# Absorbed queries formed on 64-row halves of the array, half of them inside the first score slots, and one block for prologue and stream

**Trace summary.** One profiled execution on the slowest core, in us unless ns is written; L12 is line 12 of the kernel. 1 busy time (PEld: TensorE's weight loads), 2 busy tenths in 40 slices (PEclk: granted clock), 3 DMA queues, 4 the chain that ended last, 5 costly groups with the idle time before them and its releaser, 6 DMA issues. The chain is left out here.

```text
span 1564.2 us, 19703 instructions
## 1 busy us (share of the span) xinstructions
PE 1453.2 (93%) x6882; PEld 1159.9 (74%) x6882; DVE 1084.7 (69%) x1541; ACT 728.0 (47%) x1256; POOL 348.0 (22%) x317
## 2 busy tenths in 40 slices
PE   4989999999999999999999999999999988887458
PEld 4877888888888888888888888888888866665333
DVE  6534767676767676777677766767676767794976
ACT  3433444444444444444444444444444344664645
POOL 3320212121212121222121212121212122241520
PEclk9999999999999999999999999999999998999658
DMA  4762333233324333342334233414341333785000
GB/s 167 214 205 91 108 125 105 78 125 108 112 72 131 118 98 100 119 130 93 111 122 138 85 114 112 152 65 130 117 141 48 114 138 99 276 270 126 0 1 27
DMA packets 144690, 183.30 MB, mean 117 GB/s; under 512 B 11448, under 2 KB 81592, under 8 KB 144592
## 3 DMA queue, kind: packets, MB, share of 16 engines
q1 hardware_dynamic: 141904, 179.42, 35.1%
q0 software_dynamic: 2688, 2.62, 1.0%
HBM read 147.92 MB, written 36.70 MB: 118 GB/s over the span
## 5 line engine op out<-in xcount | busy, mean ns | idle before, releaser
L609 DVE TENSOR_TENSOR p_lo<-scores,p_hi 128x512 fp32r<-128x512 f32 (+1 forms) x208 | 272.1, 1308 | 275.4 <-ACT p_hi L550 275.4
L682 POOL TENSOR_TENSOR acc<-scores,acc 128x512 f32<-128x512 f32 (+1 forms) x176 | 229.4, 1303 | 794.1 <-ACT scores L543 794.0
L98 PE MATMUL psum<-p_hi,nat_hi 128*128 128x512 f32 (+1 forms) x832 | 337.7, 406 | 11.6 <-DVE p_lo L609 10.0
L543 ACT ACTIVATE scores<-scores 128x512 f32<-128x512 f32 (+1 forms) x208 | 131.3, 631 | 454.4 <-DVE scores L602 454.3
L98 PE MATMUL psum<-aq_hi,ct_hi 128*128 128x512 f32 (+1 forms) x832 | 329.3, 396 | 0.0
L100 PE MATMUL psum<-p_hi,nat_lo 128*128 128x512 f32 (+1 forms) x832 | 327.3, 393 | 0.0
L99 PE MATMUL psum<-p_lo,nat_hi 128*128 128x512 f32 (+1 forms) x832 | 326.3, 392 | 0.0
L100 PE MATMUL psum<-aq_hi,ct_lo 128*128 128x512 f32 (+1 forms) x832 | 325.8, 392 | 0.0
L99 PE MATMUL psum<-aq_lo,ct_hi 128*128 128x512 f32 (+1 forms) x832 | 325.2, 391 | 0.0
L98 PEld LDWEIGHTS psum<-p_hi,nat_hi 128*128 128x128 f32 (+1 forms) x832 | 157.8, 190 | 45.9 <-DVE p_lo L609 14.6
L100 PEld LDWEIGHTS psum<-p_hi,nat_lo 128*128 128x128 f32 (+1 forms) x832 | 157.3, 189 | 34.5
(11 more groups left out here) (201 smaller groups left out, 1482.8 us busy)
## 6 DMA issues: line engine op xcount, KB each, us to landing
nat_raw<-in_ctx SPq DMA_DIRECT2D x192, 256.0 KB
rawt<-in_ctx SPq DMA_DIRECT2D x96, 256.0 KB
aq_raw<-in_L_ffn_w SPq DMA_DIRECT2D x64, 256.0 KB, 3.3
ctx_sums<-ostage SPq DMA_DIRECT2D x16, 1024.0 KB, 6.4
sums_raw<-ctx_sums SPq DMA_DIRECT2D x32, 512.0 KB, 7.2
absorbed_q<-stage SPq DMA_DIRECT2D x32, 448.0 KB, 4.3
aq_raw<-absorbed_q SPq DMA_DIRECT2D x56, 256.0 KB, 3.1
w_quantised<-w_out SPq DMA_DIRECT2D x32, 128.0 KB, 3.0
```

The lines of the kernel that those rows point to most:

```text
L98: mm(out, wh, xh, start=first, stop=False)
L543: act.activation(scores[0:r, n % SCORES, :], scores[0:r, n % SCORES, :], ACT.Exp).then_inc(s_exp, 1)
L609: dve.tensor_tensor(p_lo[0:r, n % PTILES, :], scores[0:r, n % SCORES, :], p_hi[0:r, n % PTILES, :], ALU.subtract).then_inc(s_plo, 1)
L682: pool.tensor_tensor(acc[0:r, u % 2, :], scores[0:r, n % SCORES, :], before, ALU.add).then_inc(s_sum, 1)
```

**Old kernel.**

| | before |
|---|---|
| median of 3 runs | 1570.5 us (1565.8 to 1571.09) |
| the profiled execution's own time, its span | 1566.15 us, 1564.2 us |
| TensorE products (PE) | 1453.2 us busy, 93% |
| VectorE (DVE) | 1084.7 us, 69% |
| ScalarE (ACT) | 728.0 us, 47% |
| GpSimd (POOL) | 348.0 us, 22% |

**Computes.**

```python
xn = _layernorm(x, ln_gamma, ln_beta)                 # of an already normalised x
q = (xn @ w_q).reshape(B, SQ, 16, 64)                 # w_q (512, 1024)
k, v = jnp.split(context @ w_kv, 2, axis=-1)          # w_kv (512, 2048), heads of 64
scores = jnp.einsum('bqhd,bkhd->bhqk', q * 64 ** -0.5, k)
out = jnp.einsum('bhqk,bkhd->bqhd', jax.nn.softmax(scores), v).reshape(B, SQ, 1024) @ w_out + b_out
x = x + out * jnp.tanh(gate[0])
# then a causal self-attention of 16 heads on bf16 operands, and a feed-forward with quantised operands
```

**Patch.** The prologue has no block of its own: its parts run at the head of each engine's program in the stream's block. The zero-padded q is gone; a product of an absorbed query reads the 64 rows of its head from q and from the key weight, the two heads of a pair are issued in turn, and they write different banks of PSUM. Steps 0 to 15 (eight heads) are made in the prologue, steps 16 to 31 two at a time in eight of the first score slots. Four of the eight transposes of the key weight go ahead of q. x is loaded and measured tile by tile, gamma and beta are applied after x is transposed, by a column each instead of a row. The ring of staged results has 8 places instead of 4, and the DRAM copy is laid out by step, so that a step stores rows of 3584 bytes.

```diff
-            "absorbed": nc.dram_tensor("absorbed_q", (NB - 1, P, C, HQ), F32).ap(),
+            "absorbed": nc.dram_tensor("absorbed_q", (J, C, P, (NB - 1) * 2 * SQ), F32).ap(),
...
-        prologue(nc, A, sem, mem, M, banks, dram)
-        attention(nc, A, sem, mem, M, banks, dram)
+        attention(nc, A, sem, mem, M, banks, dram, prologue(nc, A, sem, mem, M, banks, dram))
...
-    RING = 4
+    RING = 8
+    G = J * C
+    HALF_J = J // 2
+    FIRST = HALF_J * C
...
-                for c in range(C):
-                    n = j * C + c
-                    for e in range(2):
-                        if n >= 2:
-                            pe.wait_ge(s_stage[e], n - 1)
-                        w = slice(c * P, (c + 1) * P)
-                        split3(pe.matmul, banks[(2 * n + e) % 4], wk_hi[:, j, w], wk_lo[:, j, w],
-                               q_hi[:, j % 2, e, :], q_lo[:, j % 2, e, :], True, True).then_inc(s_ab, 1)
...
+    def absorb(pe, n):
+        j, c = n // C, n % C
+        pe.wait_ge(s_q_lo, j + 1)
+        pe.wait_ge(s_wt_lo, j + 1)
+        w = slice(c * P, (c + 1) * P)
+        rows = [slice(DH * e, DH * (e + 1)) for e in range(2)]
+        for e in range(2):
+            if n >= 2:
+                pe.wait_ge(s_stage[e], n - 1)
+            pe.matmul(absorbed_bank(n, e), wk_hi(j)[rows[e], w], q_hi(j)[rows[e], :], start=True, stop=False)
+        for e in range(2):
+            pe.matmul(absorbed_bank(n, e), wk_hi(j)[rows[e], w], q_lo(j)[rows[e], :], start=False, stop=False)
+        for e in range(2):
+            pe.matmul(absorbed_bank(n, e), wk_lo(j)[rows[e], w], q_hi(j)[rows[e], :], start=False, stop=True).then_inc(s_ab[e], 1)
+
+    def pro_pe(pe):
+        pe.wait_ge(s_id, 1)
+        for t in range(RT):
+            pe.wait_ge(s_xn, t + 1)
+            for c in range(C):
+                pe.transpose(banks[c][:, t * P:(t + 1) * P], x[:, t, c * P:(c + 1) * P], ident[:, :]).then_inc(s_xt, 1)
+        for j in range(HALF_J):
+            wk_t(pe, j)
+        pe.wait_ge(s_xt_lo, C)
+        q_t(pe, 0)
+        q_t(pe, 1)
+        for j in range(HALF_J):
+            for c in range(C):
+                absorb(pe, C * j + c)
+            for use in fronts_after(j):
+                (wk_t if use[0] == "k" else q_t)(pe, use[1])
+        pe.wait_ge(s_q_lo, J)
+        pe.wait_ge(s_wt_lo, J)
...
+    PER_SLOT = 2
+    VISITS = range(-AHEAD + 1, -AHEAD + 1 + (G - FIRST) // PER_SLOT)
+
+    def late(g):
+
+        v = g - VISITS.start
+        return range(FIRST + PER_SLOT * v, FIRST + PER_SLOT * (v + 1)) if g in VISITS else ()
...
@@ -769,6 +850,8 @@
             t_scores(pe, n)
         if turned(n + 2):
             t_tr(pe, ctx_tile(n + 2))
+        for m in pro["late"](g):
+            pro["absorb"](pe, m)
...
+        for m in pro["late"](g):
+            pro["staged"](act, m, 0)
...
+        for m in pro["late"](g):
+            pro["staged"](dve, m, 1)
```

More of the change, by code:

```diff
@@ L163, in build @@
                 ("ct_hi", [P, KT, C, P], F32R), ("ct_lo", [P, KT, C, P], F32R),
+                ("mx", [P, HALF], F32), ("mb", [P, HALF], F32),
+                ("aq_raw", [P, 2, HALF], F32),
                 ("scores", [P, SCORES, HALF], F32),
@@ L175, in build @@
         M["chain"], M["norms"] = Chain(sem("chain")), 0
-        M["s_var"], M["s_std"], M["s_x"] = sem("variance_ready"), sem("sqrt_ready"), sem("x_loaded")
+        M["s_var"], M["s_std"], M["s_x"] = sem("variance_ready"), sem("sqrt_ready"), [sem(f"x_tile_loaded{t}") for t in range(RT)]
         M["s_ht"], M["s_htc"] = sem("h_transposed"), [sem("ht_even_ready"), sem("ht_odd_ready")]
@@ L234, in prologue @@
-    stage = mem.put("stage", [P, RING, NB, 2, SQ], F32, at=max(end, mem.next))
+    RING = 8
+    G = J * C
+    HALF_J = J // 2
+    FIRST = HALF_J * C
+    HW = INNER // 2
+    base = mem.offset["ct_hi"]
+    (x, xt_hi, xt_lo), at = mem.run(base, (
+        ("x_pro", [P, RT, D], F32), ("xt_hi", [P, C, ROWS], F32R), ("xt_lo", [P, C, ROWS], F32R)))
+    (xt, wq_hi, wq_raw, qa_hi, qa_lo, wk_raw_b), end = mem.run(mem.offset["ct_lo"], (
+        ("xt_affine", [P, C, ROWS], F32), ("wq_hi", [P, 2, C, HW], F32R), ("wq_raw", [P, 2, C, HW], F32),
+        ("q_first_hi", [P, HALF_J, ROWS], F32R), ("q_first_lo", [P, HALF_J, ROWS], F32R),
+        ("wk_raw_second", [P, C, HW], F32)))
@@ new lines, in prologue @@
+    wq_lo = mem.put("wq_lo", [P, 2, C, HW], F32R, at=mem.offset["wq_raw"])
+    (qb_hi, qb_lo, wkb_hi, wkb_lo), end = mem.run(max(end, mem.offset["p_hi"]), (
+        ("q_second_hi", [P, HALF_J, ROWS], F32R), ("q_second_lo", [P, HALF_J, ROWS], F32R),
+        ("wk_second_hi", [P, HALF_J, D], F32R), ("wk_second_lo", [P, HALF_J, D], F32R)))
+    assert end <= mem.offset["ostage"]
+    stage = mem.put("stage", [P, RING, NB, 2, SQ], F32, at=mem.offset["ostage"])
+    half_bytes = C * HALF * 4
+    wka_hi = mem.put("wk_first_hi", [P, HALF_J, D], F32R, at=mem.offset["aq_hi"] + half_bytes)
@@ L235, in prologue @@
+    wka_lo = mem.put("wk_first_lo", [P, HALF_J, D], F32R, at=mem.offset["aq_lo"] + half_bytes)
+    wk_raw_a = mem.put("wk_raw_first", [P, C, HW], F32, at=mem.offset["ostage"] + (RING - 2) * NB * 2 * SQ * 4)
+    gb = M["gb"]
     ident, ident_bf, mv, std, rawt = (M[n] for n in ("ident", "ident_bf", "mv", "std", "rawt"))
-    s_x, s_g, s_b, s_w = M["s_x"], sem("gamma_loaded"), sem("beta_loaded"), sem("wq_then_wk_loaded")
+    s_x, s_gb = M["s_x"], [sem("gamma_loaded"), sem("beta_loaded")]
+    s_wq_in, s_wk_in = [[sem(f"{w}_{h}_half_loaded") for h in ("first", "second")] for w in ("wq", "wk")]
@@ L244, in prologue @@
     s_q, s_q_hi, s_q_lo = sem("q_done"), sem("q_hi_ready"), sem("q_lo_ready")
     s_wt, s_wt_hi, s_wt_lo = sem("wk_transposed"), sem("wk_hi_ready"), sem("wk_lo_ready")
-    s_ab, s_stage = sem("absorbed_done"), [sem("first_head_staged"), sem("second_head_staged")]
-    s_st = M["s_stage_st"] = [sem(f"stage_stored{i}") for i in range(RING)]
-    s_b0 = sem("batch_0_split_step")
+    s_ab, s_stage = [sem("first_head_absorbed"), sem("second_head_absorbed")], [sem("first_head_staged"), sem("second_head_staged")]
@@ new lines, in prologue @@
+    s_st = M["s_stage_st"] = [sem(f"stage_stored_then_sums_loaded{i}") for i in range(RING)]
+    s_b0 = M["s_b0"] = sem("batch_0_split_step")
+    q_hi = lambda j: (qa_hi, qb_hi)[j // HALF_J][:, j % HALF_J, :]
+    q_lo = lambda j: (qa_lo, qb_lo)[j // HALF_J][:, j % HALF_J, :]
+    wk_hi = lambda j: (wka_hi, wkb_hi)[j // HALF_J][:, j % HALF_J, :]
+    wk_lo = lambda j: (wka_lo, wkb_lo)[j // HALF_J][:, j % HALF_J, :]
+    FRONT = {("q", 0): 0, ("q", 1): 1, ("k", 4): 2, ("q", 2): 3, ("k", 5): 4, ("q", 3): 5, ("k", 6): 6,
+             ("q", 4): 7, ("k", 7): 8, ("q", 5): 9, ("q", 6): 10, ("q", 7): 11}
@@ new lines, in prologue, with q_bank, wk_bank, absorbed_bank @@
+    AT = {use: what for what, use in FRONT.items()}
+    def q_bank(j):
+        return banks[FRONT["q", j] % 4]
+    def wk_bank(j):
+        return banks[FRONT["k", j] % 4 if j >= HALF_J else 4 + j]
+    def absorbed_bank(n, e):
+        return banks[4 + (2 * n + e) % 4]
+    def load_inputs(sp):
+        col = lambda a: a.rearrange("(c p) -> p c", p=P)
+        for t in range(RT):
+            sp.dma_start(x[:, t, :], dram["x"][:, t, :]).then_inc(s_x[t], 16)
+        wq_dram = A["L0_xattn_w_q"].rearrange("(c p) n -> p c n", p=P)
+        wk_dram = A["L0_xattn_w_kv"].rearrange("(c p) n -> p c n", p=P)
+        sp.dma_start(wq_raw[:, 0, :, :], wq_dram[:, :, 0:HW]).then_inc(s_wq_in[0], 16)
+        sp.dma_start(wk_raw_a[:, :, :], wk_dram[:, :, 0:HW]).then_inc(s_wk_in[0], 16)
+        sp.dma_start(gb[:, 0, :], col(A["L0_xattn_ln_gamma"]), allow_slow_non_contiguous=True).then_inc(s_gb[0], 16)
+        sp.dma_start(gb[:, 1, :], col(A["L0_xattn_ln_beta"]), allow_slow_non_contiguous=True).then_inc(s_gb[1], 16)
+        for k in range(RAWT):
+            sp.dma_start(rawt[0:kr(k), k, :], A["ctx_1024"][0, k * P:k * P + kr(k), :]).then_inc(M["s_rawt"][k], 16)
+        sp.dma_start(wk_raw_b[:, :, :], wk_dram[:, :, HW:INNER]).then_inc(s_wk_in[1], 16)
+        sp.dma_start(wq_raw[:, 1, :, :], wq_dram[:, :, HW:INNER]).then_inc(s_wq_in[1], 16)
@@ new lines, in store_absorbed, with identities @@
+    def store_absorbed(sp, n):
+        for s in s_stage:
+            sp.wait_ge(s, n + 1)
+        sp.dma_start(dram["absorbed"][n // C, n % C, :, :],
+                     stage[:, n % RING, 1:NB, :, :].rearrange("p b h q -> p (b h q)")).then_inc(s_st[n % RING], 16)
+    def identities(pool):
+        for i, one in enumerate((ident, ident_bf)):
+            pool.memset(one[:, :], 0.0).then_inc(s_id0, 1)
+            pool.wait_ge(s_id0, i + 1)
+            pool.affine_select(out=one[:, :], in_=one[:, :], compare_op=ALU.not_equal, fill=1.0, base=0,
+                               pattern=[[-1, P]], channel_multiplier=1).then_inc(s_id, 1)
@@ new lines, in wq_low, with split_batch_0 @@
+    def wq_low(pool, i):
+        h, c = i // C, i % C
```

(171 more changed lines are left out.)

169 lines of the change are left out of this document (3 added, 166 removed).

**Effect.** The kernel now needs 1.4% less time.

The changed kernel takes 1545.72 us (median of 4 runs, 1544.77 to 1548.86) against 1569.62 us before: a ratio of 0.9855, 95% interval 0.9832 to 0.9878, or 22.8 us less by the ratio. The profiled execution took 1548.86 us, the longest of the four.

The account below looks back on a forecast made before the run. The prediction took TensorE to bound the kernel. Savings of 26.6 us (halves, border, transposes) less 7 us of losses (copies, q's low parts, changes and start) gave about -20 us: 1550 us, range 1542 to 1560.

Parts of the forecast that it names:

- TensorE bounds the kernel: Prologue and stream: TensorE almost never waits, so what is taken from it in the first 100 us comes off the end.
- row groups overlap: Self-attention: sixteen products finish within 0.40 us, not 0.9 us in turn, so two halves should cost one product.
- the saving is 21.6 us, less what waits give back: Absorbed queries, 192 products, about 43 us: halves side by side save 96 x 0.225 = 21.6 us of TensorE.
- the pauses for copies: 16 early steps: 0.68 us of TensorE and a 0.687 us VectorE copy each, two in flight; 2.5 us lost.
- the start comes later: Prologue: a later start, counted with changes between full and half arrays as one loss of 3 us.
- The changes and the start: One loss term of 3 us: changes between full and half arrays, and a later start.
- a slow start of the scores that did not stay as it was: First score products: slow ones, 0.43 us and more apart, were to stay.
- The first four transposes of the key weight: Prologue: four transposes move into time spent waiting for x, saving an estimated 2 us.
- The border of the blocks: Between prologue and stream: the border held TensorE for 2.98 us, and that goes.
- a wait of 1.5 us for q's last low part: A new TensorE wait for the last low parts of q, counted as a loss of 1.5 us.
- The prediction's rival: Absorbed queries: f32 halves run in turn, nothing of 21.6 us saved, new waits remain, about 1573 us; no separate chance given.

**Why the prediction was right, and where its terms were off.**

**The main cause.** 1569.6 us became 1545.7 us because two products over 64 rows of the array (the halves) run beside each other, at the price of one over 128, and the new prologue lets that time through. With the products alone put back to 128 rows, everything else of the change kept, the kernel took 1562.0 us, 16.3 us more, and its first value product, the first product behind the changed stretch, came 14.4 us later: 14 to 16 us of the gain are the halves. The new prologue without them was 0.42% faster than the kernel before, about 7 us. The two help each other: at the first value product the halves bring 8.9 us in the old prologue (160.2 to 151.3 us, with an unpadded q), the new prologue without the halves brings 8.6, and both together 23.0.

**That TensorE bounds the kernel**, so that what is saved in the first 100 us comes off the end, held: the first value product came 23.0 us earlier, the last one 22.5.

**That row groups overlap** was read from the self-attention, whose sixteen products over 32 rows finish in 0.40 us. It holds for f32 products over 64 rows: a pair starts every 0.23 us. The Trainium skill, page "TensorEngine Tiling (Array Packing)", section Tiling Modes, says that different tiles can execute weight loads and products in parallel. The traces agree and show more: with three products of one head issued ahead of three of the other, the two heads still started together, and the time was 1545.98 us against 1545.72.

**That the saving is 21.6 us, less what waits give back.** The absorbed queries are formed in 32 steps; 16 early ones stand in the prologue in four groups, 16 late ones in eight score slots. 21.6 us, 96 product times, is the gross; 3.6 us are lost in the early steps and 3.2 in the late ones, so the net is about 15. One group takes 30.70 - 27.04 = 3.66 us instead of 12 x 0.23 = 2.76, so 3.6 us for the four; half of it is a pause for the copies in the middle of each group (starts at 28.31, 28.79, 29.13 and 29.46 us instead of 0.23 apart). The eight score slots with late steps cost 14.2 us more than slots without them, instead of 11.0. The rest is the change between 128 and 64 rows: each shows as two starts of 0.32 to 0.34 us instead of 0.23, about 0.2 us, and there are 24 of them. So the pauses for copies, put at 2.5 us, measured about 1.8; the changes cost about 5 us, more than the 3 us allowed for them and a later start together.

**That the start comes later** was wrong in sign: the first product of q started at 19.98 us instead of 23.50, 3.5 us earlier. The changes and the start, one term of 3 us in the sum, measured about 5 - 3.5 = 1.5; that two misses of opposite sign met in one term is luck. Together with the shorter pauses and a slow start of the scores that did not stay as it was (0.9 us, because the granted clock came back after five score products instead of ten), this is why the gain was 23 us and not 20. The transposes of x began at 9.80 us instead of 19.08. Of these 9.3 us, 2.7 were gained up to the variance, with x measured tile by tile as it lands, and 2.4 behind it, where x is no longer multiplied by gamma first. Another 4.0 the prediction did not have: in the kernel before, two VectorE operations on 128x4 values each ended only when the GpSimd operation running beside it did; in the changed kernel they are through before GpSimd's first such operation, at 10.98 us. The kernel before, then the changed one:

```profile
13.07 4.64 POOL L296 TENSOR_TENSOR wq_lo<-wq_raw,wq_hi 128x1024 fp32r<-128x1024 f32 x2 [7.25 <-ACT wq_hi L363]
13.38 2.05 DVE L210 TENSOR_TENSOR std<-std,var 128x4 f32<-128x4 f32 x1
```

```profile
8.30 0.16 DVE L209 TENSOR_TENSOR std<-std,var 128x4 f32<-128x4 f32 x1
```

Most of the 9.3 us is lost again before q: VectorE waits 2.8 us for beta, and TensorE 4.63 us for the low part of x. The first four transposes of the key weight do fall into that wait, as forecast (1.97 us from 13.39).

**The border of the blocks, 2.98 us, less a wait of 1.5 us for q's last low part.** The gap from the prologue's last product to the first score product shrank by 1.5 us, as this sum says, and the wait for the low part measured 1.41. But the border is not shown to be what was saved: with the border put back into the changed kernel the gap was 4.6 us instead of 4.5, against 6.0 before the change, and the kernel took 1545.0 us, which is no difference. Why the wait at the border was 1.9 us there and 2.98 in the kernel before was not separated.

**The other side.** The prediction's rival was that the halves run in turn; no trace shows that. The rival that did exist was not named: halves put into the old prologue, nothing else changed, made the kernel slower, 1574.4 us, a ratio of 1.0042. There TensorE, now faster, waited about 1.3 us in seven of the eight pairs of heads, 1.0 us of it for a copy that VectorE began only after 1.39 us of splitting the zero-padded q, and behind all but the first two of these waits the granted clock fell to 1.2 GHz for about seven products (0.83 on the mean of a window). With q unpadded, so that ScalarE and VectorE split it in one operation each, the same old prologue took 1560.2 us, 14 us less. So the single split of q, which the prediction passed over, is a condition of the gain in the old prologue; the change happens to contain it, and a padded q in the new prologue was not tried. Moving q's products behind the four steps added nothing clear (1558.8 us). The Trainium skill's page "TensorEngine Tiling (Array Packing)", section Performance Considerations, warns that tiling speeds up TensorE but not the copies out of PSUM; the waits of 1.0 us for a copy with the halves alone are that case.

**What the rest of the new prologue is worth.** From halves with an unpadded q in the old prologue to the whole change the first value product moved from 151.3 to 137.2 us, 14.1 us. With q's products already behind the steps, and read from two timelines: 3.5 us is the earlier start, 2.2 us the gap up to the first score product (6.7 against 4.5 us), and 8.4 us lies between the first product of q and the last of the prologue, the growth of the first score slots counted in. There the old layout had every store ahead of the stream: the DMA share reached 1.08 and TensorE stood 4.0 us in two waits at the end. Which of four parts of the change brings the 8.4 us - the late steps in score slots, a ring of eight, rows of 3584 bytes, four transposes ahead of q - was not separated.

**What to carry to other kernels.**

Where a product contracts over 64 rows, read and write the two halves as independent products into different banks instead of padding with zeros, but count first whether copies out of PSUM and the splits that feed them keep up with twice the rate. A bound engine made faster can end slower: a wait of a microsecond that comes back every pair costs its own length and, here, a lower clock behind it. Compare a point in the stream behind the changed stage, not only the end, when single executions scatter by several microseconds.

**What the runs showed of the hardware.**

- The two 64-row halves take products past the order of issue: with three products of one head issued before three of the other, both heads' first products started at 27.39 us together, and the run time did not change.
- A single product over 64 rows and 512 columns is no shorter than one over 128: 0.22 to 0.23 us to the next in the same half.
- With a wait of about 1.3 us in each pair of heads (halves in the old prologue) the granted clock fell from 2.4 to 1.2 GHz behind the wait that ended at 51.30 us and behind each later one, and came back some seven products later; behind the first two (33.84 and 42.57 us) it stayed at 2.4.
- A change between products over 128 and over 64 rows costs about 0.2 us: two starts of 0.32 to 0.34 us instead of 0.23, and 0.4 us in each score slot with two changes.
- A VectorE operation on 128x4 values took 0.16 to 0.18 us with GpSimd idle, and 2.05 and 2.26 us while GpSimd ran operations on 128x1024 values of about 2.3 us each; both pairs ended together. With halves and an unpadded q in the old prologue GpSimd began a little later (13.22 us), the same two operations ahead of it took 0.16 us, and the next one, at 13.25, took 2.35.
